# A third buffer for the two parts of P, and a new order of the steps, in a fused vision transformer kernel

## Chip, cores and metric

The kernel runs on one NeuronCore of a Trainium2 chip. The metric is device time in microseconds (us) for one call, the median of three runs. The profile is one execution, taken by the hardware profiler.

## What is computed

64 images of 3 x 224 x 224 are cut into 196 patches of 16 x 16, embedded into 256 features, and a class token is put in front (197 tokens). Then one block of attention with 16 heads of 16 features (layer norm ahead, SiLU on q, k and v, causal mask) and one feed-forward block (squared ReLU, and a spiking neuron over 5 steps in place of the output activation), each added to its input:

```python
h = einsum(patches, W) + b; h = concat([cls_tok, h], axis=1)
x = layernorm(h); q, k, v = silu(x @ Wq.T), silu(x @ Wk.T), silu(x @ Wv.T)
scores = (q/|q|) @ (k/|k|).T * (|q| * sq) * (|k| * sk)       # per head
probs = softmax(where(tril, scores, -inf))
h = h + (probs @ v) @ Wo.T
x = layernorm(h); y = square(relu(x @ W_fc.T)) @ W_proj.T
h = h + mean over 5 steps of spikes of (mem = 0.9*mem + y - (mem > 1))
```

## The kernel before

Images go in pairs, 32 pairs, so a pair has 32 heads (`SLOTS`), numbered 0 to 31. The work on a pair is cut into 450 steps, and the table `STEPS_AT` gives every step a place in time, in units of a head: `"p2": (22.706, ...)` is the place of `p2` of head 0. `order()` takes each place modulo 32. So one round of the program contains one instance of every step, for up to five different pairs (from two rounds ahead to two behind), and each of the five engines runs its own steps in the order of these numbers (`run`). Within an engine the order is fixed; between engines semaphores decide.

The steps that the text below speaks of, with the engine and the line:

- `embed_mm` (TensorE, L440; six thirds, 2 groups), `turn1_mm`, `back1_mm` (transposes for the first layer norm, L450, L472), `qk_mm` (L484 to L486), `g_mm` (L518), `v_mm` (L497 to L499), `ot_mm` (L583), `wo_mm` (L595), `ffn1_mm` (L610 to L612), `ffn2_mm` (L622): 32-bit matmuls
- `score` (TensorE, L529, L531): q k of one head; `smax` (VectorE, L848, L852): its masked row maximum. After 16 heads the maxima are turned, split into three bf16 rows (`max1` L734, `max2` L738 on ScalarE, `max3` L998 on GpSimd), and SP writes them into the q stack (`max_rows`, L417), so that `st` can subtract them
- `st` (TensorE, L550 to L554): the transposed scores of one head less the maximum, into one of two PSUM banks T
- `exp` (ScalarE, L745): the exponential as fp16 into `p1`; `p1` (ScalarE, L748): the same exponential in fp32 in place in the bank; `p2` (VectorE, L863): the rest, bank less `p1`, as fp16 into `p2`, which frees the bank
- `pv` (TensorE, L570 to L575): six 16-bit matmuls with `p1`, `p2` and v; `o` (VectorE, L872): sum of the parts for four heads
- on ScalarE also `embed_out` (L644), `turn1_out` (L650), `apply1` and `apply2` (L656), `back1_out` (L661), `back2_out` (L665), `tanh_v` (L699), `part0_v` (L707), `part1_v` (L713), `part0_q` (L723), `part1_q` (L727), `ot_out` (L753), `relu` (L763)
- on VectorE also `back1_rest` (L896), `back2_rest` (L901), `q_hat` (L834), `spikes` (L912, L915, L920; steps 0 to 5 for the first half of the features, 6 to 11 for the second; step 4 and step 10 free the PSUM bank), `residual` (L881), `stats1` (L809)
- on GpSimd `part2_q` (L994), `part2_v` (L988), `rest_v` (L981), `rstd` (L952 and behind), the split of the FFN weights (`split_w`, L1016, L1019, first pair only); on SP `restack` (L410, L412), `max_rows` (L417), `load_x` (L399), `store` (L422)

PSUM has three banks D for all of the 32-bit matmuls, two S for the scores, two T for `st` and one O for `pv`; `bank_uses` deals them out by the same places in time. A step that opens a bank waits for the step that frees its last use. `p1` and `p2` have two buffers each, by the head's parity. So `exp` of head n waits for `pv` of head n-2:

Of the kernel before, what the change touches and what calls it, by code (L numbers as in the profile page):

```python
# [66 lines left out]
def spike_thresholds():  # L67
# [31 lines left out]
    "load_x": (-46.283,),  # L99
    "embed_mm": (-35.593, -34.665, -34.057, -32.968, -31.136, -30.944),  # L100
    "embed_out": (-32.203, -30.283),
    "turn1_mm": (-29.017, -28.804),
    "turn1_out": (-28.011, -27.851),
    "stats1": (-27.936, -27.824),
    "rstd1": (-27.517,),
    "apply1": (-24.491, -24.162, -23.433, -23.362),
    "back1_mm": (-23.601, -23.274),
    "back1_out": (-22.245, -22.230),
    "back1_rest": (-22.703, -22.407),
    "split_proj": (-42.890, -39.647),  # L110
    "qk_mm": (-22.376, -20.660, -20.002, -18.990),
    "tanh_qk": (-21.369, -20.732, -19.258, -18.429),
    "silu_qk": (-21.516, -20.720, -18.718, -18.186),
    "square": (-20.083, -19.665, -17.771, -17.450),
    "norm_mm": (-19.906, -17.916, -17.497, -16.852),
    "split_w": (-1.998, 1.465),
    "norm_out": (-16.350,),
    "over_norm": (-19.136, -18.881, -17.881, -15.801, -15.485, -15.078, -14.815, -12.483, -12.320, -11.756,
        -9.272),
    "recip": (-10.146,),  # L120
    "gate": (-7.244,),
    "g_mm": (-10.196, -9.185, -7.531, -6.304),
    "q_hat": (-8.775, -8.472, -7.033, -6.629),
    "part0_q": (-8.383, -8.253, -6.239, -3.243),
    "rest_q": (-7.662, -4.040, -2.192, -1.681),
    "part1_q": (-7.569, -4.326, -1.439, -1.031),
    "part2_q": (-5.545, -3.297, -2.000, 2.580),
    "restack": (-13.731, -13.436, -12.989, -11.491, -9.785, -8.795, -8.150, -8.091, -7.050, -4.050, -4.000,
        -2.228),
    "v_mm": (-11.749, -5.860, -4.641, -2.653),  # L130
    "tanh_v": (-9.713, -6.711, -2.556, -1.762),
    "silu_v": (-9.326, -5.079, -0.977, -0.574),
# [10 lines left out]
    "max_mm": (15.926, 34.697),
    "max1": (16.307, 35.766),
    "max_rest": (16.759, 35.918),
    "max2": (18.511, 36.315),
    "max3": (17.125, 35.688),
    "max_rows": (9.899, 37.676),
# [946 lines left out]
```

## Time and profile before

| | |
|---|---|
| median of 3 runs | 2189.92 us (2188.03 to 2193.62) |
| the profiled execution | 2189.86 us |
| its span | 2188.0 us |
| TensorE busy / weight loads | 93% / 71% |
| VectorE, ScalarE, GpSimd busy | 82%, 67%, 47% |
| mean granted TensorE clock | 0.97 of full |

The span runs from the first to the last instruction. Busy time is the union of an engine's instructions; matmuls overlap, so a busy TensorE is not TensorE at its peak. The chain of waits follows the work that ended last back from the end, at each step to what released it.

### The profile page before, as it was taken

The numbers are of one execution on the slowest core, as the hardware profiler recorded it, in microseconds if no ns is written. First come the engines' busy times: TensorE is split into PE (matmuls) and PEld (weight loads), VectorE is DVE, ScalarE is ACT, GpSimd is POOL, SyncE is SP. The second block draws the span as 40 slices with busy tenths as digits, with TensorE's granted clock in tenths as the row PEclk, the third lists the DMA queues.
The fourth block names the chain that finished last, engine by engine and source line by source line (L and its number), as shares of the span: only waits on it lengthen the run. The fifth ranks groups of instructions, "written<-read, shape, count | busy, mean of one in ns | idle before, by whom it ended". The sixth has DMA issues, their size and how long they took to land.

```text
span 2188.0 us, 54999 instructions
## 1 busy us (share of the span) xinstructions
PE 2040.8 (93%) x18304; PEld 1552.7 (71%) x18304; DVE 1802.4 (82%) x7360; ACT 1468.9 (67%) x4001; POOL 1032.1 (47%) x2374
## 2 busy tenths in 40 slices
PE   4789999999999999999999999999999999999886
PEld 3467777777777777777777777777777777777664
DVE  4577888888888888888888888888888888888863
ACT  2367666677766667776667776666777666677651
POOL 1434444455454545544445544444554545455421
PEclk7679999999999999999999999999999999999998
DMA  3211222112222212122211212221112222121200
GB/s 129 79 57 46 76 76 76 47 55 59 69 76 76 71 46 60 54 76 76 76 61 43 72 54 76 76 76 49 56 56 70 76 76 72 46 58 54 54 9 15
...
## 3 DMA queue, kind: packets, MB, share of 16 engines
...
## 4 chain that ended last, share of the span: by engine, by line
PE 68%; DVE 17%; ACT 8%; issue 3%; POOL 2%; DMA 1%; SPq 0%; ACTq 0%; DVEq 0%; POOLq 0%
PE bankD L622 14%; PE bankD L440 8%; PE bankD L610 4%; PE bankD L611 3%; PE bankD L612 3%; PE bankT L554 3%; PE bankT L552 3%; DVE rr L915 3%; PE bankS L531 3%; DVE p L863 3%; PE bankD L484 3%; ACT nt L656 3%; PE bankD L595 2%; PE bankD L485 2%; PE bankD L486 2%
## 5 line engine op out<-in xcount | busy, mean ns | idle before, releaser
L745 ACT ACTIVATE p<-bankT 128x266 f16<-128x266 f32 x1024 | 396.6, 391 | 349.3 <-PE bankT L554 221.4
L863 DVE TENSOR_TENSOR p<-bankT,p 128x266 f16<-128x266 f32 x1024 | 426.7, 427 | 91.7 <-ACT bankT L748 85.3
L852 DVE CUSTOM_DVE_ANT_0 bankS<-bankS,rowmask 128x197 f32<-128x197 f32 x1024 | 409.1, 400 | 0.0
L748 ACT ACTIVATE bankT<-bankT 128x266 f32<-128x266 f32 x1024 | 382.1, 385 | 0.0
L622 PE MATMUL bankD<-hs,wproj 128*128 128x394 f32 x1024 | 376.3, 500 | 0.0
L848 DVE CUSTOM_DVE_ANT_0 bankS<-bankS,rowmask 69x69 f32<-69x69 f32 x1024 | 239.8, 234 | 113.7 <-PE bankS L531 113.4
L440 PE MATMUL bankD<-x_sb,wtok 128*128 128x392 f32 x768 | 289.1, 508 | 8.5 <-DMA btok<-b_tok 8.5
L994 POOL TENSOR_TENSOR part<-th,part 128x394 bf16<-128x394 f32 x128 | 119.7, 935 | 323.2 <-ACT part L727 323.2
L554 PE MATMUL bankT<-keymask,eyeb 128*128 128x197 bf16 x1024 | 255.8, 252 | 0.0
L552 PE MATMUL bankT<-qst,kst 99*128 99x197 bf16 x1024 | 255.1, 251 | 0.0
L531 PE MATMUL bankS<-kst,qst 96*128 96x197 bf16 x1024 | 246.5, 254 | 0.0
L622 PEld LDWEIGHTS bankD<-hs,wproj 128*128 128x128 f32 x1024 | 180.4, 191 | 92.1
L1009 POOL TENSOR_TENSOR hs<-rr 128x394 f32<-128x394 f32 x256 | 213.5, 844 | 66.7 <-ACT rr L763 66.7
L550 PE MATMUL bankT<-qst,kst 99*128 99x69 bf16 x1024 | 204.8, 200 | 20.1 <-DVE p L863 9.5
L529 PE MATMUL bankS<-kst,qst 96*128 96x69 bf16 x1024 | 198.9, 201 | 9.4 <-DMA kst<-part 4.5
L570 PE MATMUL bankO<-vst,p 128*128 128x51 bf16 x1024 | 191.7, 190 | 12.6 <-DVE p L863 12.4
L610 PE MATMUL bankD<-l2H,wfcH 128*128 128x394 f32 x512 | 196.0, 383 | 1.6 <-DVE l2L L901 1.2
L440 PEld LDWEIGHTS bankD<-x_sb,wtok 128*128 128x128 f32 x768 | 136.3, 193 | 75.2 <-DMA btok<-b_tok 8.5
L574 PE MATMUL bankO<-vst,p 69*128 69x51 bf16 x1024 | 188.6, 187 | 0.0
L572 PE MATMUL bankO<-vst,p 128*128 128x51 bf16 x1024 | 187.1, 185 | 0.0
L571 PE MATMUL bankO<-vst,p 128*128 128x51 bf16 x1024 | 187.0, 185 | 0.0
L575 PE MATMUL bankO<-vst,p 69*128 69x51 bf16 x1024 | 187.0, 185 | 0.0
(130 smaller groups left out, 6357.7 us busy)
## 6 DMA issues: line engine op xcount, KB each, us to landing
...
```

The lines of the kernel that those rows point to most:

```text
L440: mm = pe.matmul(psum_of("embed", m, p)[:, 0:2 * PATCHES], wtok[:, k, m * P:(m + 1) * P], x_sb[:, k, :], start=(k == 0), stop=(k == KC - 1))
L531: pe.matmul(s[:, TAIL:PCOLS], qst[b][0:KROWS, at, q0 + TAIL:q0 + TOK], kst[b][0:KROWS, k0:k0 + TOK], start=True, stop=True).then_inc(full_ ...
L552: pe.matmul(t[:, TAIL:PCOLS], kst[b][:, k0:k0 + P], qst[b][:, at, q0:q0 + TOK], start=False, stop=False, skip_group_check=True)
L554: pe.matmul(t[:, 0:TOK], eyeb[:, :], keymask[:, :], start=False, stop=True, skip_group_check=True).then_inc(full_of("st", n, p), 1)
L610: pe.matmul(y, upper, l2H[:, k, :], start=(k == 0), stop=False)
L622: mm = pe.matmul(psum_of("ffn2", m, p)[:, 0:T2], wproj[:, f, m * P:(m + 1) * P], hs[:, f, :], start=(f == 0), stop=(f == FC - 1))
L745: act.activation(p1[:, n % 2, 0:PCOLS], psum_of("st", n, p)[:, 0:PCOLS], ACT.Exp)
L748: act.activation(psum_of("st", n, p)[:, 0:PCOLS], psum_of("st", n, p)[:, 0:PCOLS], ACT.Exp).then_inc(s_p1, 1)
L848: dve.tensor_tensor_reduce(out=head, in0=head, in1=rowmask[0:TAIL, 0:TAIL], scale=1.0, scalar=2 * NEG, op0=ALU.add, op1=ALU.max, accum_out ...
L852: dve.tensor_tensor_reduce(out=tail, in0=tail, in1=rowmask[:, TAIL:PCOLS], scale=1.0, scalar=2 * NEG, op0=ALU.add, op1=ALU.max, accum_out= ...
L863: dve.tensor_tensor(p2[:, n % 2, 0:PCOLS], psum_of("st", n, p)[:, 0:PCOLS], p1[:, n % 2, 0:PCOLS], ALU.subtract).then_inc(free_of("st", n, ...
L1009: pool.tensor_tensor(hs[:, f, :], rr[:, f % 2, :], rr[:, f % 2, :], ALU.mult).then_inc(s_hs, 1)
```

## The change

Three buffers for `p1` and `p2` in place of two. The buffer of a head is its running number over all pairs modulo 3, and `exp` now waits for `pv` of the head three before. All places in `STEPS_AT` are new. Two lines stand here for the table; what it moves where is shown below.

```diff
-    "part2_v": (12.556, 15.702, 16.926, 23.425),
+    "part2_v": (-0.626, 11.783, 13.423, 19.440),
-    "store": (82.273,),
+    "store": (91.122,),
...
-        p1 = sb("p1", [P, 2, PWIDE], F16)
-        p2 = sb("p2", [P, 2, PWIDE], F16)
+        p1 = sb("p1", [P, 3, PWIDE], F16)
+        p2 = sb("p2", [P, 3, PWIDE], F16)
...
             def pv(p, b, n):
-                g, hh, w = n // 4, n % 4, n % 2
+                g, hh, w = n // 4, n % 4, (SLOTS * p + n) % 3
...
             def exp_half(p, b, n):
-                if SLOTS * p + n > 1:
-                    act.wait_ge(s_pv, SLOTS * p + n - 1)
+                if SLOTS * p + n > 2:
+                    act.wait_ge(s_pv, SLOTS * p + n - 2)
                 wait_full(act, "st", n, p)
-                act.activation(p1[:, n % 2, 0:PCOLS], psum_of("st", n, p)[:, 0:PCOLS], ACT.Exp)
+                act.activation(p1[:, (SLOTS * p + n) % 3, 0:PCOLS], psum_of("st", n, p)[:, 0:PCOLS], ACT.Exp)
...
             def part2(p, b, n):
                 dve.wait_ge(s_p1, SLOTS * p + n + 1)
-                dve.tensor_tensor(p2[:, n % 2, 0:PCOLS], psum_of("st", n, p)[:, 0:PCOLS], p1[:, n % 2, 0:PCOLS],
+                dve.tensor_tensor(p2[:, (SLOTS * p + n) % 3, 0:PCOLS], psum_of("st", n, p)[:, 0:PCOLS], p1[:, (SLOTS * p + n) % 3, 0:PCOLS],
                                   ALU.subtract).then_inc(free_of("st", n, p), 1)
```

The places that the prediction speaks of. VectorE in the middle of a round, from step 6 of `spikes` (L912) to step 11 (L920), before:

```order
L912 TENSOR_SCALAR rr<-bankD 128x394
L834 SCALAR_TENSOR_TENSOR th<-bankD,th 128x394
L915 SCALAR_TENSOR_TENSOR rr<-bankD,rr 128x394
L834 SCALAR_TENSOR_TENSOR th<-bankD,th 128x394
L915 SCALAR_TENSOR_TENSOR rr<-bankD,rr 128x394 x2
L863 TENSOR_TENSOR p<-bankT,p 128x266
L915 SCALAR_TENSOR_TENSOR rr<-bankD,rr 128x394
L848 ISA bankS,mx<-bankS,rowmask 69x69
L848 ISA mx 69x1
L852 ISA bankS,mx<-bankS,rowmask 128x197
L852 ISA mx 128x1
L920 SCALAR_TENSOR_TENSOR rr<-rr,h 128x394
```

The same stretch of VectorE now:

```order
L912 TENSOR_SCALAR rr<-bankD 128x394
L848 ISA bankS,mx<-bankS,rowmask 69x69
L848 ISA mx 69x1
L852 ISA bankS,mx<-bankS,rowmask 128x197
L852 ISA mx 128x1
L915 SCALAR_TENSOR_TENSOR rr<-bankD,rr 128x394
L834 SCALAR_TENSOR_TENSOR th<-bankD,th 128x394
L915 SCALAR_TENSOR_TENSOR rr<-bankD,rr 128x394
L834 SCALAR_TENSOR_TENSOR th<-bankD,th 128x394
L915 SCALAR_TENSOR_TENSOR rr<-bankD,rr 128x394 x2
L920 SCALAR_TENSOR_TENSOR rr<-rr,h 128x394
L863 TENSOR_TENSOR p<-bankT,p 128x266
```

The `p2` of head 2 (L863) went from ahead of the last comparison to behind step 11. Of the two maxima, that of head 23 is now between the first comparisons, that of head 24 further down.

ScalarE from `exp` 16 to `back1_out` (L661), before (`relu` 1, an L763, stands right ahead of the first row):

```order
L745 ACTIVATE p<-bankT 128x266
L707 ACTIVATE vst<-tv 69x16x16
L745 ACTIVATE p<-bankT 128x266
L748 ACTIVATE bankT<-bankT 128x266 x2
L656 ACTIVATE nt<-nt,nw 128x256
L656 ACTIVATE nt<-nt,nw 69x256
L763 ACTIVATE rr<-bankD 128x394
L656 ACTIVATE nt<-nt,nw 128x256
L656 ACTIVATE nt<-nt,nw 69x256
L763 ACTIVATE rr<-bankD 128x394 x2
L661 ACTIVATE lnH<-bankD 128x394 x2
```

ScalarE there now, from `relu` 1, which stands right behind `exp` 16, to `exp` 18 (the next row behind is L661 x2):

```order
L763 ACTIVATE rr<-bankD 128x394
L748 ACTIVATE bankT<-bankT 128x266
L745 ACTIVATE p<-bankT 128x266
L748 ACTIVATE bankT<-bankT 128x266
L656 ACTIVATE nt<-nt,nw 128x256
L656 ACTIVATE nt<-nt,nw 69x256
L763 ACTIVATE rr<-bankD 128x394
L656 ACTIVATE nt<-nt,nw 128x256
L763 ACTIVATE rr<-bankD 128x394
L656 ACTIVATE nt<-nt,nw 69x256
L763 ACTIVATE rr<-bankD 128x394
L745 ACTIVATE p<-bankT 128x266
```

`relu` 1 moved behind `exp` 16, `part0_v` 3 (L707) moved ahead of `exp` 14, the last `apply1` comes one `relu` later, and `exp` 18 moved ahead of `back1_out`.

TensorE behind `ffn1_mm` 1, `score` 0, `st` 14, `score` 1 and the first matmul of `pv` 12 before:

```order
L529 MATMUL bankS<-kst,qst 128x69
L531 MATMUL bankS<-kst,qst 128x197
L550 MATMUL bankT<-qst,kst 128x69
L552 MATMUL bankT<-qst,kst 128x197
L554 MATMUL bankT<-keymask,eyeb 128x197
L529 MATMUL bankS<-kst,qst 128x69
L531 MATMUL bankS<-kst,qst 128x197
L570 MATMUL bankO<-vst,p 128x51
```

And now `st` 14, `st` 15, `score` 0 and the first matmul of `pv` 12:

```order
L550 MATMUL bankT<-qst,kst 128x69
L552 MATMUL bankT<-qst,kst 128x197
L554 MATMUL bankT<-keymask,eyeb 128x197
L550 MATMUL bankT<-qst,kst 128x69
L552 MATMUL bankT<-qst,kst 128x197
L554 MATMUL bankT<-keymask,eyeb 128x197
L529 MATMUL bankS<-kst,qst 128x69
L531 MATMUL bankS<-kst,qst 128x197
L570 MATMUL bankO<-vst,p 128x51
```

`st` 15 moved up to `st` 14, and both ahead of `score` 0; `score` 1 moved behind `ffn1_mm` 2.

## Rows read from the trace of the kernel before

**Rows 1.** The page: busy time of each engine and share of the span

```profile
PE 2040.8 (93%) x18304; PEld 1552.7 (71%) x18304; DVE 1802.4 (82%) x7360; ACT 1468.9 (67%) x4001; POOL 1032.1 (47%) x2374
```

**Rows 2.** Windows: stretch, length, PE, PEld, DVE, ACT, POOL busy, clock, DMA, GB/s

```profile
600.00:1000.00 400.00, 387.23 (x3557) 294.34 (x3554) 344.89 (x1418) 280.79 (x771) 201.59 (x463) 1.00 0.22 65
```

**Rows 3.** Waits: who waited for whom: us in total, times, longest

```profile
ACT p L745 <- PE bankO L575: 122.9, 164, 2.7
...
PE bankT L550 <- DMA qst<-mp: 8.5, 7, 4.2
...
PE bankS L529 <- DMA kst<-part: 4.5, 1, 4.5
```

**Rows 4.** Chain of waits, 827 to 892 us: start, length, what

```profile
828.28 0.40 ACT p L745
...
837.62 0.21 PE bankT L550
...
847.24 0.42 PE bankD L484
...
874.46 0.44 DVE p L863
...
880.31 1.56 PE bankD L595 x4
```

**Rows 5.** Timeline, ScalarE and one of TensorE: start, length, [idle before <- releaser]

```profile
827.73 0.25 PE L554 MATMUL bankT<-keymask,eyeb 128*128 128x197 bf16 x1
...
840.85 0.42 ACT L707 ACTIVATE vst<-tv 69x256 bf16<-69x256 f32 x1
...
842.99 0.49 ACT L763 ACTIVATE rr<-bankD 128x394 f32<-128x394 f32 x1
...
845.57 0.89 ACT L661 ACTIVATE lnH<-bankD 128x394 fp32r<-128x394 f32 x2 [0.34 <-PE bankD L472]
...
888.50 0.39 ACT L745 ACTIVATE p<-bankT 128x266 f16<-128x266 f32 x1 [1.38 <-PE bankO L575]
...
892.38 0.40 ACT L745 ACTIVATE p<-bankT 128x266 f16<-128x266 f32 x1 [0.41 <-PE bankO L575]
```

**Rows 6.** Timeline of TensorE at `ffn1_mm` 5, behind a 16-bit matmul

```profile
843.62 0.42 PE L610 MATMUL bankD<-l2H,wfcH 128*128 128x394 f32 x1
843.88 0.34 PE L611 MATMUL bankD<-l2L,wfcH 128*128 128x394 f32 x1
844.06 0.34 PE L612 MATMUL bankD<-l2H,wfcL 128*128 128x394 f32 x1
```

**Rows 7.** Timeline of VectorE at the last two comparisons

```profile
879.26 0.43 DVE L863 TENSOR_TENSOR p<-bankT,p 128x266 f16<-128x266 f32 x1
879.60 0.56 DVE L915 SCALAR_TENSOR_TENSOR rr<-bankD,rr 128x394 f32<-128x394 f32 x1
```

**Rows 8.** Timeline of ScalarE and TensorE at `ot_out` 1 and `g_mm` 3

```profile
876.11 0.49 ACT L753 ACTIVATE oT<-bankD 128x394 f32<-128x394 f32 x1
...
876.74 0.44 PE L518 MATMUL bankD<-g_sb,hcols 64*128 64x198 f32 x2
```

**Rows 9.** Timeline of VectorE and GpSimd in the first round, statistics and layer norm

```profile
69.95 0.29 DVE L813 BATCH_NORM_AGGREGATE mv<-st 128x2 f32<-128x6 f32 x2
...
70.67 0.23 POOL L952 TENSOR_SCALAR nw<-mv 128x4 f32<-128x4 f32 x1
```

**Rows 10.** Timeline of ScalarE and TensorE, draining

```profile
2120.59 0.39 ACT L745 ACTIVATE p<-bankT 128x266 f16<-128x266 f32 x1 [0.93 <-PE bankO L575]
...
2121.80 0.20 PE L570 MATMUL bankO<-vst,p 128*128 128x51 bf16 x1 [0.88 <-DVE p L863]
```

**Rows 11.** Line 417 and timeline of SP and TensorE around it

```profile
DMA to landing us min/median/max: 1.8/1.9/3.6
...
836.27 1.81 SPq L417 DMA_DIRECT2D qst<-mp  x3
...
840.09 0.20 PE L550 MATMUL bankT<-qst,kst 99*128 99x69 bf16 x1
```

More of the change, by code:

```diff
@@ L98 @@
 STEPS_AT = {
[L99 to L132, printed above, removed]
@@ L143 @@
[L143 to L148, printed above, removed]
[3 rows of a table removed]
-    "exp": (20.909, 23.064, 23.620, 24.352, 26.876, 27.059, 30.065, 31.356, 31.395, 32.345, 34.100, 34.272,
[12 rows of a table removed]
-    "o_div": (31.665, 36.404, 38.974, 39.637, 42.132, 48.001, 50.237, 57.984),
-    "ot_mm": (52.129, 56.100),
-    "ot_out": (51.563, 55.939),
-    "wo_mm": (57.756, 58.311),
-    "residual": (59.543, 59.583),
@@ L181 @@
[L181 to L183 removed]
+    "load_x": (-46.401,),
+    "embed_mm": (-35.612, -34.849, -34.051, -32.876, -31.314, -31.031),
+    "embed_out": (-32.442, -30.069),
+    "turn1_mm": (-29.799, -28.059),
+    "turn1_out": (-27.931, -27.816),
+    "stats1": (-28.272, -28.023),
+    "rstd1": (-27.504,),
+    "apply1": (-24.349, -23.907, -23.102, -22.902),
@@ new lines @@
+    "back1_mm": (-23.997, -23.786),
+    "back1_out": (-22.209, -22.206),
+    "back1_rest": (-22.499, -22.242),
+    "split_proj": (-46.296, -44.496),
+    "qk_mm": (-22.311, -20.748, -20.125, -19.721),
+    "tanh_qk": (-21.199, -20.869, -19.116, -18.480),
+    "silu_qk": (-20.873, -20.657, -19.078, -18.178),
+    "square": (-20.474, -19.828, -17.571, -17.333),
+    "norm_mm": (-19.373, -17.793, -17.152, -16.872),
+    "split_w": (-1.435, 1.231),
+    "norm_out": (-16.347,),
+    "over_norm": (-19.954, -19.098, -18.836, -18.509, -16.238, -15.822, -14.971, -13.952, -12.577, -11.764,
+        -9.463),
@@ new lines @@
+    "recip": (-10.296,),
+    "gate": (-8.270,),
+    "g_mm": (-9.510, -9.362, -6.612, -6.300),
+    "q_hat": (-9.154, -8.214, -7.031, -6.356),
+    "part0_q": (-8.452, -8.108, -5.682, -2.340),
+    "rest_q": (-7.835, -3.986, -2.357, -1.723),
+    "part1_q": (-6.504, -3.303, -0.578, -0.267),
+    "part2_q": (-3.678, -0.401, 2.809, 3.151),
+    "restack": (-12.073, -12.054, -11.660, -10.387, -10.031, -7.034, -6.976, -6.691, -6.492, -5.051, -3.831,
+        -1.070),
+    "v_mm": (-11.556, -5.704, -5.210, -2.210),
@@ new lines @@
+    "tanh_v": (-9.575, -6.963, -4.250, -1.844),
+    "silu_v": (-9.451, -5.316, -0.656, -0.341),
+    "part0_v": (-8.411, -1.725, 0.329, 4.738),
+    "rest_v": (-5.133, 2.828, 7.095, 13.581),
+    "part1_v": (-1.906, 11.008, 13.296, 17.440),
+    "part2_v": (-0.626, 11.783, 13.423, 19.440),
+    "score": (4.847, 5.057, 5.153, 6.550, 6.647, 6.845, 7.087, 7.942, 8.757, 9.460, 11.441, 11.659, 13.074,
+        13.485, 14.434, 14.967, 15.716, 16.461, 17.136, 17.883, 19.064, 21.607, 22.359, 23.717, 25.181,
+        25.900, 29.008, 29.138, 31.368, 31.534, 33.467, 34.181),
@@ new lines @@
+    "o_div": (30.097, 36.409, 37.313, 43.610, 45.062, 49.244, 50.890, 57.980),
+    "ot_mm": (51.005, 55.314),
+    "ot_out": (50.793, 56.615),
+    "wo_mm": (58.605, 58.751),
+    "residual": (58.899, 59.180),
+    "turn2_mm": (60.102, 60.510),
+    "turn2_out": (60.644, 61.150),
+    "stats2": (60.694, 61.024),
+    "rstd2": (62.538,),
+    "apply2": (64.637, 64.676, 64.888, 65.671),
+    "back2_mm": (66.306, 66.422),
+    "back2_out": (67.116, 67.524),
+    "back2_rest": (66.556, 67.256),
+    "ffn1_mm": (68.118, 68.731, 69.016, 70.559, 70.683, 71.525, 75.461, 78.236),
@@ L184 @@
+    "relu": (68.819, 70.652, 72.253, 73.013, 73.346, 75.149, 76.738, 78.884),
+    "square_relu": (68.722, 69.065, 69.209, 72.117, 72.653, 73.335, 73.897, 79.766),
+    "ffn2_mm": (79.649, 80.538, 81.966, 81.976, 84.459, 84.560, 85.582, 87.197),
+    "spikes": (83.116, 83.488, 83.688, 85.263, 85.632, 85.965, 88.179, 88.776, 89.454, 89.678, 90.220, 90.514),
+    "store": (91.122,),
 }
```

32 lines of the change are left out of this document (10 added, 22 removed), and 30 rows, old and new, of the table STEPS_AT.

## The prediction

> **What bounds the kernel now.** I read the page first. TensorE is busy 93% of the 2188.0 us span, VectorE 82%, ScalarE 67% [rows 1]; in the middle 400 us it is 387 of 400 [rows 2]. That would leave at most 3% in idle time, but a busy matmul is not an issued one, so I went on to the waits. There the third buffer has its target: ScalarE waited 164 times, 122.9 us in all, for the last matmul of a PV group (L575) before an exponential L745 [rows 3]. ScalarE is not the fullest engine, so the question is how often that wait lies on the path. The chain of waits through one round says so. A round is 64.10 us (the same L745 stands at 828.28 and at 892.38 [rows 4, 5]). Its path goes through five stretches [rows 4]:
> (a) 828.28, ScalarE: the exponential of head 9 waits for `pv` 7, and behind it the engine runs without a pause, then VectorE, until `st` of head 14 can start at 837.62;
> (b) 837.62 to 847.24, TensorE, then `back1_out` on ScalarE and `back1_rest` on VectorE: `qk_mm` 0 waits for them at 847.24;
> (c) 847.24 to about 873.8, TensorE without a wait, up to `st` 1, whose exponential feeds `p2` 1 on VectorE at 874.46;
> (d) 874.46 to 880.31, VectorE without a pause: `wo_mm` 1 needs the bank that the fifth comparison of `spikes` (step 10) frees;
> (e) 880.31 to 892.38, TensorE again, to `pv` 7 of the next round.
> So the buffer wait is on the path at one place of a round, (a); most of the 122.9 us is not.
>
> **The change, stretch by stretch.** All counts of instructions stay; only their order, bank numbers and the one wait change. One price is used throughout: a 32-bit matmul that follows a 16-bit one. L610 at 843.62 holds TensorE 0.26 us to the next matmul, the following ones 0.18 [rows 6]: 0.08 to 0.09 for each such switch. The new order has five fewer in a round (74 changes of kind become 64, counted in the two orders), but only those on the path count.
>
> (c) `g_mm` 0 and 1 stand side by side (a score between them moved ahead), and `v_mm` 0 runs straight into `ffn2_mm` 4: two switches less, -0.18. `st` 1 and everything up to L863 at 874.46 come 0.2 earlier.
>
> (d) VectorE has to do one `p2` less before step 10: `p2` 2 stood between the last two comparisons (starts 879.26 and 879.60, so 0.34) and now stands behind the last one [rows 7]. TensorE does not gain it, though. `g_mm` 3 takes the bank that `ot_out` 1 (L753) frees; it ran at 876.11 and `g_mm` 3 followed at 876.74 [rows 8]. In the new order `part0_v` 0 and `p1` 2 stand ahead of it on ScalarE, about 0.4 us each of which 0.1 overlaps the next (a copy of L707 took 0.42 [rows 5]), so 0.3 each, and I put L753 at 876.85 (0.2 from (c) taken off) and `g_mm` 3 at 877.4. From there `g_mm` 3 itself (0.4), a score (0.1), `v_mm` 1 (six matmuls of 0.12 and a switch, 0.8), `wo_mm` 0 (1.56 for its four [rows 4], the last 0.2 beside the next, 1.35): `wo_mm` 1 starts at 880.1, against 879.7 when VectorE frees its bank. Measured from the 0.2 gained in (c) that is 0. Bounds: -0.35 (all of `p2`) to +0.3 (L753 later by one more exponential). I take 0, since the nearest row, L753 to L518, binds.
>
> (e) One switch less (`v_mm` 2 follows `wo_mm` 1), -0.09; one score more ahead of `st` 9, +0.12. But the exponential of head 9 no longer needs `pv` 7, only `st` 9 (and `pv` 6). Before, ScalarE stood idle for 0.41 ahead of it, and `st` 9 had ended at 827.97, 0.31 before it started [rows 5]. So it gains nearly 0.3 by the wait and 0.09 by the switch and gives back 0.12: net -0.25. What else it needs: `part1_q` 3 and `part0_v` 2 are now just ahead of it on ScalarE, 0.8 us that stood earlier; the engine was idle for 1.38 ahead of `exp` 6, which now has more room [rows 5], so they fit, with nothing to spare. If they do not, (e) is 0: bounds -0.4 to 0.
>
> (a) From this exponential to `st` 14 the same instructions run on the two engines; `pv` 11 slips into a wait of TensorE. 0, and 0.05 at most gained.
>
> (b) Here the order costs. `st` 14 and 15 are adjacent, ahead of `score` 0; `st` 15 waits for its bank 0.1 to 0.2 and `score` 3 for the maximum of head 1, which now follows two `p2`: +0.1. On ScalarE `relu` 1 (0.49 long) takes the place of `part0_v` 3 (0.42) behind `exp` 16, and `exp` 18 stands ahead of `back1_out`, where 0.3 us were idle [rows 5]: +0.1. `exp` 14 starts earlier, without its wait for `pv` 12, but the `relu` behind it was not late. Sum +0.2; bounds 0 to +0.5 (all of `exp` 18 and the late `score` 3 in the open).
>
> Sum of a round: (a) 0, (b) +0.2, (c) -0.2, (d) 0, (e) -0.25, about -0.27 to -0.3. I take -0.28 for 29 full rounds, -8.1 us. The path is a loop, so the terms add: no stretch starts earlier than the one before lets it.
>
> **Ends.** Filling: the last `part2_q` of the first pair ran behind both halves of the split of the FFN weights (L1016, L1019); now the split starts earlier, some 2 to 3 us less for the first score. But the next layer norm on GpSimd waits for VectorE's statistics, which ended at 70.24; it began at 70.67 [rows 9], and only these 0.4 stay. Draining: without the other pairs' work, `exp` 18 waits 0.93 for `pv` 16, and `pv` 18 then 0.88 for `p2` [rows 10]; with three buffers that goes. Between 0 and 1.8 for two such places; I take 1.2. Ends together -1.6.
>
> **Sum.** The profiled execution took 2189.86 us, 1.9 around its span, and stands at the median (2189.92). 2189.9 - 8.1 - 1.6 = 2180.2.
>
> **POOL and SP.** `part2_v` 0 and `rest_v` 1 now stand ahead of the last `part2_q`: it ends some 2 us later. TensorE waited for restacked keys once, in the first round [rows 3], so that is priced at nothing. The store leaves its place between two restacks, where SP waited for `spikes` before it could issue them; the restacks are earlier, and nobody on the path waited for them. The x load moves ahead of the second `max_rows`, past it in SP's queue, so right behind the first one.
>
> **A rule to weigh.** The buffer removes a wait of ScalarE alone, the engine with the lowest share of the three [rows 1, 3]. The Trainium skill, Perfetto Trace Analysis, section Identifying the Most-Contended Engine, says to optimise the engine with the highest occupancy first, and to judge TensorE's headroom by its weight loads rather than by matmul time. Its weight loads are at 71%, so by that rule VectorE comes first and a buffer that frees ScalarE is worth 0: the time stays 2190; by the chain it is worth what (a) and (e) show. That result is the first rival.
>
> **Rivals.**
> 1. Nothing moves (2185 to 2194). TensorE has 387 busy of 400 [rows 2], and what the new order gives in (c) and (e) it takes in (b): at the upper bounds of (b) and (e), +0.5 - 0.2 + 0 = +0.3 a round less the ends; at their middles about -0.1, 2186. For it: the margins in (d) and (e) are a few tenths wide. Against: the chain has L745 behind L575 in every round.
> 2. More than forecast (2165 to 2173): ScalarE's `ot_out` is not late in (d), and (b) costs nothing: -0.35 and -0.2 more, of which half is likely, so 2189.9 - 29 x 0.55 - 1.6 = 2172.
> 3. Slower: the x load collides. Its 1176 KB now start right behind the three rows of maxima that `st` 16 needs. Those land 1.9 us after issue, at most 3.6; the three were issued from 836.27 to 838.08, so the last at about 837.5, and `st` 16 started at 840.09 [rows 11]: about 0.7 us to spare. In seven places the trace shows the late case, 8.5 us of waits [rows 3]. If every landing took 3.5, each round would pay 0.9: 2180 + 31 x 0.9 = 2208. It decides from a landing over 2.6 us. Against it: an x load followed the second group of maxima at once before too, and those landings are in the same median.
>
> **Chances.** Forecast 2174 to 2186: 0.50. Rival 1: 0.27. Rival 2: 0.12. Rival 3 and an order worse than its bounds: 0.11. About 0.3% (6.6 us) is what a measurement tells from no change. Of the forecast's share a little lies above 2183.3: faster 0.56, same 0.32, slower 0.12. The likeliest case alone gives 2174 to 2186; the range that holds 8 in 10, with the bounds of (b), (d) and (e), is 2168 to 2196.
>
> **What would show it.** Right: the interval between equal instructions of two rounds at 63.8; L745 of head 9 releases from L554 (`st`), not L575; `wo_mm` 1 follows `wo_mm` 0 without idle time; L575 nearly gone from ScalarE's waits. Wrong: `qk_mm` 0's wait grown from 0.58 to 0.9 or more with the round still 64.1 (rival 1); VectorE's L915 still releasing `wo_mm` 1; a wait of `st` for the DMA of the maxima in every round (rival 3); a new wait of TensorE in (c), which had none.

## The result and the profile after

The changed kernel takes 2164.37 us (median of 5 runs, 2160.39 to 2169.69) against 2189.92 before: ratio 0.9888, 95% interval 0.987 to 0.9906, so 24.5 us or 1.1% faster by the ratio (25.6 us between the medians; the one of before, too, is of five runs in all, from 2188.03 to 2193.62). The direction was predicted; the size was not: 2180.2 was forecast, and the time lies below the range of 2168 to 2196. The profiled execution took 2169.69, the longest of the five, with a span of 2167.8 us.

The page and the middle 400 us, which answer to [rows 1, 2]:

```profile
PE 2029.6 (94%) x18304; PEld 1553.3 (72%) x18304; DVE 1813.6 (84%) x7360; ACT 1456.3 (67%) x4001; POOL 1049.8 (48%) x2374
```
```profile
600.00:1000.00 400.00, 388.25 (x3557) 296.40 (x3556) 351.87 (x1430) 280.47 (x776) 204.09 (x459) 1.00 0.22 64
```

The waits, which answer to [rows 3] (us in total, times, longest):

```profile
ACT p L745 <- PE bankT L554: 365.8, 326, 6.1
...
PE bankD L518 <- ACT oT L753: 24.6, 29, 0.9
...
ACT p L745 <- PE bankO L575: 18.6, 34, 1.5
...
PE bankT L550 <- DMA qst<-mp: 5.1, 1, 5.1
...
PE bankS L529 <- DMA kst<-part: 2.5, 1, 2.5
```

ScalarE's wait for PV fell from 122.9 us to 18.6, as forecast, but its wait for `st` (L554) grew: in before it was 221.4 us in 228 times. The wait only changed its name. New is TensorE's 0.85 us ahead of `g_mm` 3, once in a round; the waits for late rows of maxima, seven in before, are down to the one of the first round.

The chain of waits through one round, and the exponential of head 9 at its two ends, which answer to [rows 4, 5]:

```profile
819.03 2.72 PE bankD L440 x8
...
828.19 0.21 PE bankT L550
...
837.95 0.41 PE bankD L484
...
867.62 0.43 PE bankD L518 x2
...
869.12 2.89 PE bankD L595 x8
...
882.38 2.72 PE bankD L440 x8
```
```profile
818.97 0.40 ACT L745 ACTIVATE p<-bankT 128x266 f16<-128x266 f32 x1
...
882.33 0.39 ACT L745 ACTIVATE p<-bankT 128x266 f16<-128x266 f32 x1
```

A round takes 63.4 us instead of 64.1. The chain no longer passes through the exponential of head 9 but through the embedding's matmuls (L440) beside it. That is a first hint that stretch (a) was never ScalarE's.

Distances between equal instructions, in us, each the median over the 19 rounds 8 to 26, worked out from the traces of before, of after and of five kernels of the next section:

| from, to | before | buffers only | score 22 | three merges | after | rest_q behind | rest_q late |
|---|---|---|---|---|---|---|---|
| `exp` 9 to `qk_mm` 0 (a, b) | 18.96 | 19.17 | 18.96 | 18.95 | 18.97 | 18.96 | 18.96 |
| `qk_mm` 0 to `g_mm` 0 (c) | 24.87 | 24.87 | 24.99 | 24.92 | 24.78 | 24.80 | 24.79 |
| `g_mm` 0 to `st` 1 (c) | 1.18 | 1.18 | 0.79 | 0.79 | 0.79 | 0.79 | 0.79 |
| `st` 1 to `p2` 1 (c) | 1.18 | 1.17 | 1.17 | 1.17 | 1.18 | 1.21 | 1.17 |
| `p2` 1 to `wo_mm` 1 (d) | 5.85 | 5.85 | 5.85 | 5.85 | 5.83 | 5.30 | 5.30 |
| `wo_mm` 1 to `turn2_mm` 0 (e) | 2.93 | 2.93 | 2.94 | 2.85 | 2.77 | 3.08 | 2.77 |
| `turn2_mm` 0 to next `exp` 9 (e) | 9.13 | 8.92 | 9.15 | 9.28 | 9.05 | 9.01 | 9.03 |
| round | 64.10 | 64.10 | 63.85 | 63.81 | 63.39 | 63.14 | 62.81 |

### The profile page after: what moved, and what is told of

Read it like the earlier page. It is cut to its first block, busy times and chain, and to the rows that moved or that the text cites. A ratio compares the mean times of both kernels' runs of the same rounds, so it can differ in the third digit from the quotient of the medians.

```text
span 2167.8 us, 54998 instructions
## 1 busy us (share of the span) xinstructions
PE 2029.6 (94%) x18304; PEld 1553.3 (72%) x18304; DVE 1813.6 (84%) x7360; ACT 1456.3 (67%) x4001; POOL 1049.8 (48%) x2374
## 4 chain that ended last, share of the span: by engine, by line
PE 78%; DVE 13%; ACT 4%; issue 3%; POOL 1%; DMA 0%; SPq 0%; ACTq 0%; DVEq 0%
PE bankD L622 15%; PE bankD L440 12%; PE bankD L595 5%; PE bankT L554 4%; PE bankD L610 4%; PE bankT L552 3%; PE bankS L531 3%; PE bankD L611 3%; PE bankD L612 3%; PE bankD L484 3%; DVE p L863 2%; PE bankD L485 2%; PE bankD L486 2%; DVE st L809 2%; PE bankT L550 2%
## 5 line engine op out<-in xcount | busy, mean ns | idle before, releaser
L863 DVE TENSOR_TENSOR p<-bankT,p 128x266 f16<-128x266 f32 x1024 | 417.3, 425 | 67.5 <-ACT bankT L748 64.1
L748 ACT ACTIVATE bankT<-bankT 128x266 f32<-128x266 f32 x1024 | 390.1, 388 | 0.0
L440 PE MATMUL bankD<-x_sb,wtok 128*128 128x392 f32 x768 | 289.6, 509 | 8.7 <-DMA btok<-b_tok 8.7
L554 PE MATMUL bankT<-keymask,eyeb 128*128 128x197 bf16 x1024 | 257.1, 252 | 0.0
L531 PE MATMUL bankS<-kst,qst 96*128 96x197 bf16 x1024 | 239.1, 254 | 0.0
L550 PE MATMUL bankT<-qst,kst 99*128 99x69 bf16 x1024 | 203.6, 199 | 22.9 <-DVE p L863 17.6
L529 PE MATMUL bankS<-kst,qst 96*128 96x69 bf16 x1024 | 194.1, 201 | 8.0 <-DVE mx L852 4.5
L570 PE MATMUL bankO<-vst,p 128*128 128x51 bf16 x1024 | 190.6, 190 | 9.8 <-DVE p L863 5.6
L440 PEld LDWEIGHTS bankD<-x_sb,wtok 128*128 128x128 f32 x768 | 136.8, 194 | 75.8 <-DMA btok<-b_tok 8.7
L573 PE MATMUL bankO<-vst,p 128*128 128x51 bf16 x1024 | 186.4, 186 | 0.0
L572 PE MATMUL bankO<-vst,p 128*128 128x51 bf16 x1024 | 186.4, 186 | 0.0
L571 PE MATMUL bankO<-vst,p 128*128 128x51 bf16 x1024 | 186.4, 185 | 0.0
```

The costliest lines, as they stand in the source:

```text
L440: mm = pe.matmul(psum_of("embed", m, p)[:, 0:2 * PATCHES], wtok[:, k, m * P:(m + 1) * P], x_sb[:, k, :], start=(k == 0), stop=(k == KC - 1))
L531: pe.matmul(s[:, TAIL:PCOLS], qst[b][0:KROWS, at, q0 + TAIL:q0 + TOK], kst[b][0:KROWS, k0:k0 + TOK], start=True, stop=True).then_inc(full_ ...
L550: pe.matmul(t[:, 0:TAIL], kst[b][:, k0 + P:k0 + 2 * P], qst[b][:, at, q0 + P:q0 + TOK], start=True, stop=False, skip_group_check=True)
L554: pe.matmul(t[:, 0:TOK], eyeb[:, :], keymask[:, :], start=False, stop=True, skip_group_check=True).then_inc(full_of("st", n, p), 1)
L748: act.activation(psum_of("st", n, p)[:, 0:PCOLS], psum_of("st", n, p)[:, 0:PCOLS], ACT.Exp).then_inc(s_p1, 1)
L863: dve.tensor_tensor(p2[:, (SLOTS * p + n) % 3, 0:PCOLS], psum_of("st", n, p)[:, 0:PCOLS], p1[:, (SLOTS * p + n) % 3, 0:PCOLS], ALU.subtrac ...
```

## The experiments

Each time is a median beside the kernel before on the same chip; ratios are to that one, with 95% intervals.

**The buffers without the order, and the order without the buffers.** First the order of before with `p1` and `p2` of three buffers:

```diff
-                if SLOTS * p + n > 1:
-                    act.wait_ge(s_pv, SLOTS * p + n - 1)
+                if SLOTS * p + n > 2:
+                    act.wait_ge(s_pv, SLOTS * p + n - 2)
```

> The order of before with the three buffers and the later wait, nothing else. Theory (buffer for itself): of ScalarE's waits for a PV group only the one ahead of the exponential of head 9 is on the path; st 9 had ended 0.31 us before that exponential started, so a round gets 0.31 shorter, 29 rounds give -9.0, the drain another -1.2: 2180 (2176 to 2184), and the interval between equal instructions of two rounds falls from 64.10 to 63.8. Rival 1 (only together with the order): nothing moves, 2190 within 3, since VectorE's fifth comparison of spikes still releases wo_mm 1 at the same distance. Rival 2 (the buffer is the whole change): 2164 to 2170, so that the order adds nothing.

Measured: 2188.2, ratio 0.9993 (0.9984 to 1.0002). The round stays at 64.10. The exponential of head 9 does start earlier, by 0.21 us, and nothing follows. In that run the timeline has (start, length, [idle before <- releaser]):

```profile
826.78 0.39 ACT L745 ACTIVATE p<-bankT 128x266 f16<-128x266 f32 x1 [0.20 <-PE bankT L554]
...
829.77 0.59 ACT L644 ACTIVATE hA<-bankD,btok 128x392 f32<-128x392 f32 x1
```
```profile
827.87 1.81 PE L440 MATMUL bankD<-x_sb,wtok 128*128 128x392 f32 x5
```

and before had at the same place:

```profile
831.12 0.58 ACT L644 ACTIVATE hA<-bankD,btok 128x392 f32<-128x392 f32 x1
```
```profile
829.16 1.81 PE L440 MATMUL bankD<-x_sb,wtok 128*128 128x392 f32 x5
```

`embed_out` 1 (L644), behind the exponential on ScalarE with six instructions between them, needs `embed_mm` 5. That ends at 829.16 + 1.81 = 830.97 in before, and L644 started 0.15 later, just behind `apply2`; with three buffers ScalarE is there earlier, and L644 starts 0.09 behind TensorE (827.87 + 1.81 = 829.68). So ScalarE and TensorE reached this point within 0.1 of each other. The chain of waits has to name one; it named ScalarE, and I read it as if TensorE had room.

Then the new order with two buffers (the same lines the other way round, `n % 2` for the buffer):

> The new order with two buffers and the wait of before. Theory (both parts are needed): in the new order the exponential of head 9 has st 9 and pv 7 side by side and its own work only behind them, so it pays about 0.3 us a round for pv 7 again, and exp 14, ahead of relu 0, waits for pv 12, which now stands behind score 0: another 0 to 0.5. 2164 + 29 x 0.3 to 0.8 gives 2173 to 2188, middle 2179. Rival 1 (the order carries the gain alone, since g_mm 0 and g_mm 1 side by side gave 0.4 a round and the last comparison of spikes 0.36): 2164 within 3. Rival 2 (the order only works with three buffers): 2190 or more.

Measured: 2348.48, ratio 1.0725 (1.0711 to 1.074), far worse than any theory; a round is 69.24 us. The wait that the buffers were meant for is the longest of that profile:

```profile
ACT p L745 <- PE bankO L575: 322.8, 205, 4.9
```

So neither part as a whole does anything good alone: 1.5 us for the buffers, which the interval does not tell from nothing, 159 us slower for the order, and 24.5 faster together. In the new order the exponentials stand further ahead of PV than two buffers allow. The Trainium skill, Perfetto Trace Analysis, section Identifying the Most-Contended Engine, puts the fullest engine first; the buffer by itself agrees with that: it made room on ScalarE, busy for 67%, and the time stayed within the interval of no change. What the order did for TensorE is another matter.

**One score between two gates.** The kernel before, `score` 22 moved ahead of `g_mm` 0, two buffers:

```diff
-  "score": (..., 21.720, 22.472, 23.718, ...)
+  "score": (..., 21.720, 21.760, 23.718, ...)
```

> The kernel before with one score (head 22) moved ahead of g_mm 0, so that g_mm 0 and 1 stand side by side; two buffers, nothing else. Theory (a 16-bit group between two 32-bit ones costs more than I priced): in the trace of before score 21 to st 1 is 1.40 us with the score in between, in the trace of after 1.12 for the same six groups, so a round gets 0.28 shorter, 30 rounds give -8.4: 2181.3 (2179 to 2184), period 63.82. Rival 1 (the price of the prediction, 0.09 for a switch): -2.7, 2187. Rival 2 (VectorE, which runs without a pause from p2 1 on, does not follow): 2189.7 within 2.

Measured: 2179.38, ratio 0.9957 (0.9944 to 0.9969): -9.4 us by one moved score, as the theory had it. TensorE in before (L529 starts a score, L518 is `g_mm`, L570 `pv` 0, L550 `st` 1):

```profile
871.89 0.20 PE L529 MATMUL bankS<-kst,qst 96*128 96x69 bf16 x1
...
872.10 0.47 PE L518 MATMUL bankD<-g_sb,hcols 64*128 64x198 f32 x2
872.50 0.21 PE L529 MATMUL bankS<-kst,qst 96*128 96x69 bf16 x1
...
872.72 0.46 PE L518 MATMUL bankD<-g_sb,hcols 64*128 64x198 f32 x2
873.12 0.20 PE L570 MATMUL bankO<-vst,p 128*128 128x51 bf16 x1
...
873.29 0.19 PE L550 MATMUL bankT<-qst,kst 99*128 99x69 bf16 x1
```

and with the score moved:

```profile
867.73 0.20 PE L529 MATMUL bankS<-kst,qst 96*128 96x69 bf16 x1
...
867.85 0.20 PE L529 MATMUL bankS<-kst,qst 96*128 96x69 bf16 x1
...
868.06 0.69 PE L518 MATMUL bankD<-g_sb,hcols 64*128 64x198 f32 x4
868.68 0.20 PE L570 MATMUL bankO<-vst,p 128*128 128x51 bf16 x1
868.85 0.19 PE L550 MATMUL bankT<-qst,kst 99*128 99x69 bf16 x1
```

The same six groups take 873.29 - 871.89 = 1.40 us in before and 868.85 - 867.73 = 1.12 here. This 16-bit group between two 32-bit groups costs 0.28: a score behind a score starts after 0.12, a gate behind a score after 0.21, and a lone gate holds TensorE for 0.40 where two in a row take 0.62 together. I had priced only the way into the 32-bit kind (0.09).

The reverse, in the changed kernel (`score` 22 from 22.359 to 22.550):

> The changed kernel with score 22 back between g_mm 0 and g_mm 1. Theory (the same pair has the same price in the new order: st 1 and p2 1 come 0.28 later, and VectorE runs from there to q_hat 3 without a pause): +0.28 x 29 = +8.1, 2172.5 (2169 to 2176), period 63.66. Rival 1 (0.09 for a switch, two of them): +5. Rival 2 (hidden by the new wait of g_mm 3 for ot_out): 2164 within 3.

Measured: 2171.0, ratio 0.9924 (0.9912 to 0.9937) beside after's 0.9888; the round is 63.65 instead of 63.39. The price of this place is 0.26 to 0.28 in both orders.

**Three merges, with and without the third buffer.** `score` 22 as above, `v_mm` 0 next to `ffn2_mm` 4, `v_mm` 2 next to `wo_mm` 1:

```diff
-  "v_mm": (-11.749, -5.860, -4.641, -2.653)
+  "v_mm": (-11.340, -5.860, -5.670, -2.653)
```

> The kernel before with three pairs of 32-bit groups of TensorE put side by side, as they are in the changed kernel: g_mm 0 and 1 (score 22 moved ahead), v_mm 0 and ffn2_mm 4 (v_mm 0 moved behind st 31 and pv 29), wo_mm 1 and v_mm 2 (v_mm 2 moved ahead of st 4, pv 2 and pv 3). Two buffers, every other engine's order as before. Theory (these pairs are the whole shortening of the round, and the third buffer gives none of it): by the stretches of the two traces -0.28, -0.19 and -0.16, together -0.63 a round, 30 rounds -19: 2171 (2167 to 2176). Rival 1 (the third buffer is needed for it, since pv and st groups come at other moments): 2180 or more. Rival 2 (0.09 for a pair, as predicted): 2182.

Measured: 2176.28, ratio 0.9944 (0.9932 to 0.9955). The two merges of `v_mm` gave 0.07 and 0.08 (rows `qk_mm` 0 to `g_mm` 0 and `wo_mm` 1 to `turn2_mm` 0 of the table), and 0.13 went again behind `turn2_mm` 0, perhaps because `st` 4, `pv` 2 and `pv` 3 now came later. So these two places cost no more than the 0.09 that I had taken for a switch; the 0.28 belongs to the gates. With three buffers as well:

> The three merges on the old order, with three buffers. Theory (as with the old order alone, where three buffers gave 1.5 us at the end of the program and nothing in a round): 2176.3 - 1.5 = 2175 (2173 to 2177), period 63.81. Rival (with the round shorter on TensorE the PV groups become late, and the buffer pays): a period of 63.5 and 2167.

Measured: 2173.06, ratio 0.9931 (0.9918 to 0.9943), round 63.71. From `turn2_mm` 0 to the next `qk_mm` 0 the trace has 28.14 instead of 28.22, so some of the 0.13 comes back with the buffer. It gives perhaps the 1.5 of the first run and 0.1 a round; the intervals overlap, so no more can be said.

**The tail of the new order.** Three buffers, the new order from `wo_mm` 1 to `ffn1_mm` 5, and the old one elsewhere. One more thing moved with it: steps 10 and 11 of `spikes`, which now stand ahead of `p2` 2 on VectorE, as in the changed kernel.

> Three buffers, the order of before from the middle of ffn1 (behind ffn1_mm 5) to g_mm 3, v_mm 1 and wo_mm 0, and the new order from wo_mm 1 on to ffn1_mm 5 of the next round on all engines. Theory (the stretch from wo_mm 1 to qk_mm 0 holds -0.21 and -0.08 of the round, all on TensorE, and wo_mm 1 with v_mm 2 is one of its merges): period 64.10 - 0.24 - 0.08 = 63.78 (63.7 to 63.9), 2189.3 - 29 x 0.32 = 2180, and a few us less if the rounds of 65 go. Rival 1 (the gain is in the other part, or needs both): 2186 to 2190. Rival 2 (it carries the long rounds' 7 us too): 2173.

Measured: 2172.59, ratio 0.993 (0.9917 to 0.9944): -15 us. The round is 63.89, 0.21 shorter, -6 for 29 rounds, but not where the theory had it. From `wo_mm` 1 on the stretches balance: 2.99 instead of 2.93 to `turn2_mm` 0, then 28.04 instead of 28.09 to the next `qk_mm` 0. The gain stands in (d): step 10 starts 4.92 behind `p2` 1 instead of 5.14, and `wo_mm` 1 5.64 instead of 5.85. TensorE's wait for that step, before and here:

```profile
PE bankD L595 <- DVE rr L915: 13.1, 29, 0.5
```
```profile
PE bankD L595 <- DVE rr L915: 7.0, 29, 0.2
```

That is the one `p2` less of the prediction's (d), and the changed kernel does not have this gain (5.83), since `q_hat` 3 comes later there (3.73 behind `p2` 1 instead of 3.25). Most of the rest came from the long rounds, which are gone. With the moved score (-9.4) the two runs add up to the -24.5 of the whole change, but not to its causes: (d) is in this run and not in the change.

**The long rounds.** In before, seven of the rounds took 64.4 to 65.3 us instead of 64.1, mostly every third, 5.9 us in all. In six of them `st` 16 waited for a row of maxima that came late. One of these waits (timeline of TensorE):

```profile
711.87 0.21 PE L550 MATMUL bankT<-qst,kst 99*128 99x69 bf16 x1 [0.79 <-DMA qst<-mp]
```

Rival 3 of the prediction put such waits down to the x load. The kernel before with the changed kernel's order on SyncE (x load ahead of the first image's maxima, store behind the restacks):

> The kernel before with the order of SyncE's queue of the changed kernel (x load behind the second image's maxima and ahead of the first's, the store behind ten of the restacks) and no other move. In the trace of before the third row of the second image's maxima landed 3.1 to 3.6 us after its issue instead of 1.9 in every third round, and those rounds took 64.9 to 65.3 us in place of 64.1 (seven such rounds, about 7 us in all); in the trace of after the late transfer is the x load behind the three rows. Theory (the queue's order moves the late landing from a row that st 16 waits for to a transfer that nobody waits for): -5 to -7, 2184, and no round of 65 left but one or two. Rival 1 (rival 3 of the prediction: the x load right behind the rows delays them): slower, 2195 to 2216. Rival 2 (the lateness has to do with the time of issue, not the queue's order): 2189.7 within 2, with the same long rounds.

Measured: 2190.43, ratio 1.0008 (0.9999 to 1.0017), with the same long rounds. And the changed kernel with the x load back (`load_x` -45.100):

> The changed kernel with the x load back behind the first image's maxima on SyncE's queue, as before the change; the store stays in its new place. Theory (the late landing then falls on the first of the next three rows, which st 0 has more room for, or on the row before as in the kernel before): 2164 to 2170, the upper end with long rounds every third time. Rival (the x load ahead of the rows cost something in each round): faster than 2160.

Measured: 2161.53, ratio 0.9871 (0.9857 to 0.9884), not to be told from after, no long round by a late row. The x load's place is worth nothing either way. What goes with the late rows is in the DMA view of the same stretch of before, 706 to 713 us:

```profile
q8 instruction: 1, 0.02, 1.1%
```

A packet of instructions of some 16 KB (149 of them in the run, each 0.9 to 1.5 us on its DMA engine) was under way. Counted over before, behind 200 us: of 32 rows that met such a packet between 0.5 and 1.9 us behind their issue 16 landed later than 2.4 us; of 148 others 1. In after it is 8 of 23 and 0 of 157. Which transfer meets it differs with the order: in before it was, every third round, the last row that `st` 16 waits for; in after mostly the x load behind that row (6.1 to 6.3 us to landing instead of 5.4), which nobody waits for. In the run with the new tail, where the x load and the maxima have their old places, 9 of 26 rows that met a packet were late, and 3 of 154 others, but the third row ahead of `st` 16 landed after 2.6 us at most from the fourth pair on, and no round was long. This is a coincidence in time in each of the traces counted. No run moved the packets alone, so the cause is argued, not shown.

**The idle time ahead of `g_mm` 3.** It looked like the next thing to take away. The second `ot_out` moved ahead of the exponential of head 2, and, in a smaller step, ahead of `p1` 2 only:

```diff
-  "ot_out": (50.793, 56.615)
+  "ot_out": (50.793, 55.605)     # the smaller step: 55.896
```

> The changed kernel with the second ot_out moved ahead of the exponential of head 2 on ScalarE, behind part0_v 0, where the engine stood idle for 0.37 us; the banks of g_mm 2 and g_mm 3 change places with it. Theory: TensorE's 0.85 us of idle time ahead of g_mm 3 goes, and wo_mm 1 then starts when VectorE's step 10 of spikes has freed its bank: it started 0.47 after that, so -0.47 a round, 29 rounds -13.6; and the short drops of the granted clock behind that idle time (six in the profiled run, 1.7 us each, perhaps half of that in the median run) go too: 2146 (2142 to 2152), period 62.9. Rival 1 (the idle time is not on the path, the next stretch waits for VectorE anyway): 2164 within 3, perhaps 5 less by the clock. Rival 2 (exp 2 and p2 2 come late and VectorE falls behind): slower than 2164.

> The changed kernel with the second ot_out moved ahead of one instruction of ScalarE only, p1 2, so it comes 0.29 us earlier (a p1 holds the engine for 0.38, 0.10 of it beside the next); banks as they were. Theory: the idle time ahead of g_mm 3 falls from 0.85 to 0.56, wo_mm 1 comes 0.29 earlier, and VectorE does not yet bind: -0.29 x 29 = -8.4, so 2156 (2152 to 2160), with or without the drops of the clock behind the idle time that is left. Rival (idle time not on the path): 2164 within 3.

Measured: 2164.45, ratio 0.9884 (0.9871 to 0.9898), and 2163.81, ratio 0.9885 (0.987 to 0.99). Nothing. The changed kernel around `g_mm` 3 (L834 is `q_hat` 2 and 3):

```profile
867.62 0.43 PE L518 MATMUL bankD<-g_sb,hcols 64*128 64x198 f32 x2 [0.85 <-ACT oT L753]
...
869.12 2.89 PE L595 MATMUL bankD<-oT,wo 128*128 128x394 f32 x8
```
```profile
866.99 0.49 ACT L753 ACTIVATE oT<-bankD 128x394 f32<-128x394 f32 x1
867.47 0.55 DVE L834 SCALAR_TENSOR_TENSOR th<-bankD,th 128x394 f32<-128x394 f32 x1
...
868.41 0.55 DVE L834 SCALAR_TENSOR_TENSOR th<-bankD,th 128x394 f32<-128x394 f32 x1
```

and with the early `ot_out`:

```profile
864.05 0.69 PE L518 MATMUL bankD<-g_sb,hcols 64*128 64x198 f32 x4
...
864.92 0.21 PE L529 MATMUL bankS<-kst,qst 96*128 96x69 bf16 x1 [0.18 <-DVE mx L852]
...
865.81 0.34 PE L497 MATMUL bankD<-wvH,lnH 128*69 128x256 f32 x1 [0.60 <-DVE th L834]
...
866.15 0.55 DVE L834 SCALAR_TENSOR_TENSOR th<-bankD,th 128x394 f32<-128x394 f32 x1
...
866.85 1.56 PE L595 MATMUL bankD<-oT,wo 128*128 128x394 f32 x4
```

The same idle time in other places: 0.18 ahead of a score and 0.60 ahead of `v_mm` 1, both released by VectorE. `wo_mm` 0 takes the bank that `q_hat` 3 frees: 868.41 + 0.55 = 868.96, and L595 starts at 869.12; here 866.15 + 0.55 = 866.70, and 866.85. So in (d) VectorE still binds, but no longer by the fifth comparison. Of the 29 idle times of TensorE ahead of `wo_mm` 1 that before had under `DVE rr L915` (13.1 us) none is left in after.

**VectorE up to `q_hat` 3.** So something had to leave VectorE ahead of `q_hat` 3. With the early `ot_out`, `rest_q` 0 behind step 10 of `spikes`:

```diff
-  "rest_q": (-7.835, ...)
+  "rest_q": (-5.700, ...)
```

> The changed kernel with the early second ot_out (as in the run before) and, on VectorE, rest_q 0 moved from ahead of step 6 of spikes to behind step 10. Theory (the path from p2 1 to wo_mm 1 is VectorE's run up to q_hat 3, which frees the bank of g_mm 3 for wo_mm 0, and not ot_out): q_hat 3 comes 0.54 earlier (rest_q holds the engine for 0.62, 0.08 beside the next), wo_mm 0 and 1 with it, -0.54 x 29 = -15.7: 2149 (2145 to 2154), period 62.8. Rival 1 (the fifth comparison of spikes binds next at less than that: it would be done 0.47 before wo_mm 1, so it does not) 2157. Rival 2 (part1_q 0 waits for rest_q 0 and holds up ScalarE's exponentials behind it): 2160 to 2170.

Measured: 2152.16, ratio 0.9831 (0.9818 to 0.9844). `p2` 1 to `wo_mm` 1 fell from 5.83 to 5.30, as expected; `turn2_mm` 0 gave back 0.31, since it waits for `residual` 1, which the moved instruction now delays (L881 ends at 866.56 + 1.03 = 867.59):

```profile
866.56 1.03 DVE L881 TENSOR_TENSOR h<-bankD,hA 128x394 f32<-128x394 f32 x2
...
867.69 0.63 PE L450 MATMUL bankD<-eyef,h 128*128 128x128 f32 x4
```

Then `rest_q` 0 behind `residual` 1 (-4.810) and `part1_q` 0 just ahead of `part1_q` 1 (-3.310):

> The run with rest_q 0 behind step 10, but rest_q 0 now behind residual 1 on VectorE and part1_q 0, which needs it, just ahead of part1_q 1 on ScalarE. Theory (in that run the 0.54 won up to wo_mm 1 was given back by 0.3 where turn2_mm 0 waits for residual 1, which stood behind rest_q 0): the 0.3 stays, the period goes from 63.10 to 62.8, so 2152.2 - 29 x 0.3 = 2143.5 (2141 to 2148). Rival 1 (part2_q 0 on GpSimd and the restack of the keys come late for the next round's scores): 2152 or more. Rival 2 (TensorE's own issue in the stretch behind turn2_mm 0 swallows it, VectorE being full): 2150 to 2153.

Measured: 2140.84, ratio 0.9776 (0.9763 to 0.979), round 62.81. It beats both kernels.

**More merges.** In the changed kernel, `st` 13, `score` 11 and `score` 15 from between two 32-bit groups to ahead of them:

> The changed kernel with three more 16-bit groups moved from between two 32-bit groups to ahead of them: st 13 ahead of turn1_mm 1 (ffn1_mm 0 and 1 side by side), score 11 ahead of ffn1_mm 6 (then qk_mm 2), score 15 ahead of norm_mm 2 (then norm_mm 3). Theory (each such place costs 0.1 to 0.28 wherever TensorE is the path, and it is in all three stretches): -0.3 to -0.84 a round, x 30: 2139 to 2155, middle 2148. Rival 1 (the places are hidden, since qk_mm 0 waits for VectorE and ScalarE): only the two behind qk_mm 0 count, 2150 to 2160. Rival 2 (the moved groups wait for banks that VectorE frees late): 2164 or more.

Measured: 2166.18 (2158.4 to 2167.25), ratio 0.9888 (0.9872 to 0.9904): no gain that shows. The round is 0.10 to 0.12 shorter, all of it between `qk_mm` 0 and `ffn2_mm` 0; the place ahead of `turn1_mm` 1 gave none. The two scores on top of the last kernel:

> The same with two merges on TensorE as well: score 11 ahead of ffn1_mm 6, score 15 ahead of norm_mm 2. Together they gave 0.10 a round between qk_mm 0 and ffn2_mm 0, the third of that run none. Theory: another -0.10 x 30 = -3 on the run before, 2140.5 (2137 to 2145). Rival (scores ahead of their place wait for VectorE's maxima, now that the round is shorter): no less than the run without them.

Measured: 2139.55, ratio 0.9771 (0.9758 to 0.9784), round 62.73. The fastest of all, though the 1.3 us to the run without the merges lie within the intervals.

**The clock.** The changed kernel has falls of the granted clock in the middle of the run, before has none. Windows around the one at 932 us (stretch, length, busy times, clock, DMA, GB/s):

```profile
929.00:932.60 3.60, 2.66 (x30) 2.05 (x28) 3.60 (x13) 1.61 (x5) 1.07 (x1) 1.00 0.27 73
932.60:936.20 3.60, 3.58 (x6) 1.98 (x7) 3.45 (x11) 1.87 (x5) 1.19 (x1) 0.53 0.39 95
936.20:939.80 3.60, 3.60 (x34) 2.78 (x33) 2.40 (x9) 1.42 (x5) 0.40 (x1) 0.99 0.00 0
```

TensorE was busy for 2.66 of the 3.6 us with the 0.85 idle in it, then the clock stood at half, 1.2 GHz, and six matmuls took the whole stretch. Such a round takes 65.0 to 65.3 us instead of 63.4; the profiled run has six, 10 us. To see whether the idle time goes with it, the kernel before got one like it, `ot_out` 1 behind `exp` 3, `p1` 2 and `part1_q` 0 (55.939 to 56.450):

> The kernel before with the second ot_out moved behind exp 3, p1 2 and part1_q 0 on ScalarE, so it starts 1.1 us later and g_mm 3 with it: TensorE then idles for some 1.1 to 1.2 us ahead of g_mm 3 in each round, where it idled 0.08. Theory: wo_mm 1 had 0.4 to 0.6 us of idle time ahead of it, so a round grows by 0.5 to 0.7, 29 rounds +14 to +20: 2204 to 2210; and the granted clock falls in the middle of the run at some of these places (the old order had no such fall), 1.7 us each. Rival 1 for the clock (the falls belong to other features of the new order): the middle of the run stays at full clock. Rival 2 for the time (the idle time just moves from ahead of wo_mm 1 to ahead of g_mm 3): 2189 to 2195.

Measured: 2209.46, ratio 1.0096 (1.0083 to 1.011), round 64.66, so +0.56, and two falls. TensorE's new wait, and windows around one fall:

```profile
PE bankD L518 <- ACT oT L753: 32.9, 29, 1.4
```
```profile
1332.00:1340.10 8.10, 6.97 (x51) 4.51 (x50) 7.07 (x25) 4.21 (x11) 2.00 (x3) 0.96 0.09 25
1340.10:1343.50 3.40, 3.40 (x14) 2.30 (x12) 2.44 (x9) 1.10 (x3) 0.00 (x0) 0.59 0.16 59
```

All eight profiled kernels that have a single idle time of 0.5 us or more in each round between `g_mm` 2 and `wo_mm` 0 have two to seven falls in the middle of the run; the ten that have none so long there have no fall. So the late `g_mm` 3 brings the falls, but the length of an idle time does not tell by itself where they come: before stands idle for 0.58 ahead of `qk_mm` 0 in every round and for up to 0.90 ahead of `st` 16 in the long ones, and has no fall there. What sets the two places apart stays open. Nor do the falls explain how far the runs of a kernel lie apart: before, with none in its trace, ran from 2188.03 to 2193.62, the changed kernel with the x load back, with two, from 2160.16 to 2161.95.

## Why the prediction was wrong

**(a) and (b), forecast +0.2 together, measured +0.01.** In (a), put at 0, `st` 14 came 0.12 earlier after the exponential (9.33 to 9.21). In (b), put at +0.2, from `st` 14 to `qk_mm` 0, the round lost 0.13 (9.63 to 9.76). So some of the cost came, and (a) paid for it; no run tells which of the two +0.1 it was. 0.19 x 29 = 5.5 us.

**(c), forecast -0.2, measured -0.48.** The step that failed most: "two switches less, -0.18". I had found the right two places but took one price for both, from one edge of a 32-bit group [rows 6]. The place between the gates costs 0.28, shown in both orders by moving one score; `v_mm` 0 next to `ffn2_mm` 4 gave 0.07, as priced. The other 0.13 of the stretch no run isolates. Forecast and measured differ by 0.28 a round, x 29 = 8.1 us.

**(d), forecast 0, measured -0.02, for the wrong reason.** `spikes` step 10 came 0.35 earlier from `p2` 1 and `g_mm` 3 later, both as said. But `ot_out` did not bind; `q_hat` 3 on VectorE did, at the same moment. The working also has a slip: two instructions of 0.3 and the 0.2 taken off put L753 at 876.5, not 876.85. Measured from `p2` 1 it came 0.66 later (1.65 to 2.31), which is the two instructions. With 876.5 the same sum would have ended at 879.7, where VectorE frees the bank, a gain of about 0.35; the slip hid that the wait for `q_hat` 3 was missing, so that (d) came out at 0 was luck.

**(e), forecast -0.25, measured -0.24, for the wrong reason.** I gave the gain to the exponential that no longer waits for `pv` 7. With the buffers alone that wait went and the round stayed at 64.10. The gain lies in the order: 0.16 between `wo_mm` 1 and `turn2_mm` 0, of which `v_mm` 2 next to `wo_mm` 1 gave 0.08 by itself (forecast 0.09), and 0.08 behind it. What gave the other 0.16 no run isolates.

**The rounds: forecast -8.1, measured 0.71 x 29 = -20.6.** The terms as written add up to -0.25, 7.3 us, and not to the -0.28 that I took. Of the 0.71, single moves show 0.42 (0.27, 0.07 and 0.08); the rest is the new order's, and not traced to single steps.

**What the sum left out.** The long rounds (about -6; rival 3 knew of them and looked at them only as a danger), and the falls of the clock, about +10 in the profiled run and perhaps half of that in the median. Both are outside a sum that goes through one good round.

**The ends, forecast -1.6.** The buffers alone gave 1.5 us, against 1.2 for the drain, but within the noise. Filling gave more than the 0.4: `qk_mm` 0 of the fourth pair began 3.0 us earlier, and TensorE's wait for restacked keys fell from 4.5 [rows 3] to 2.5. The two profiled spans differ by 20.2 us; with -20.6 for the rounds, about -6 for the long ones and +10 for the falls, about -4 is left for the ends.

**The rivals.** Rival 2 (more than forecast, 2165 to 2173) came nearest in the number, but by luck: of its two terms (d) gave nothing, and the size came mostly from (c), which it left alone. Rival 1 was right on the buffer and wrong on the change. Rival 3 fell: in after the third row ahead of `st` 16 landed after 2.4 us at most from the fourth pair on, under the 2.6 from which it was to decide, and the x load's place did nothing in either order. That the change is faster was forecast, then, in part for reasons that did not hold.
